# The sums over d in a recommendation kernel: one VectorE operation per tile in place of four GpSimd additions

### What is the reference?

```python
def cin_layer(h, h0, W, b):
    z = einsum('bhd,bmd->bhmd', h, h0).reshape(B, -1, D)
    return relu(einsum('oc,bcd->bod', W, z) + b[None, :, None])

y0 = cin_layer(e, e, W0, b0)                     # 128 outputs
next_hidden, direct0 = y0[:, :64], y0[:, 64:]
direct1 = cin_layer(next_hidden, e, W1, b1)      # 128 outputs
z = sum(concatenate([direct0, direct1], 1), -1)  # the sums over d
h = concatenate([z, dense_ctx], 1)               # 192 + 16
h = maximum(h @ W_top1 + b_top1, 0)
h = maximum(h @ W_top2 + b_top2, 0)
y = h @ W_top3
```

### Which lines change?

GpSimd's `sum_over_d`, with its buffer `sums` and its semaphore `halved`, goes. VectorE gets a `sum_over_d` of one `tensor_reduce` that sums both layers of a tile, called at the same step of the loop.

```diff
         @block.gpsimd
-            def sum_over_d(t):
-                pool.wait_ge(y1_out, t + 1)
-                pool.wait_ge(y0_out, 3 * (t + 1))
-                n = COLS // 2
-                src, to = relus[:, t % 2, :, :], sums[:, :, 0:n]
-                while n > BT:
-                    halved_so_far[0] += 1
-                    pool.tensor_tensor(to, src[:, :, 0:n], src[:, :, n:2 * n], ALU.add).then_inc(halved, 1)
-                    pool.wait_ge(halved, halved_so_far[0])
-                    src, n = to, n // 2
-                    to = sums[:, :, 0:n]
-                pool.tensor_tensor(feats[:, :, t * BT:(t + 1) * BT], src[:, :, 0:n], src[:, :, n:2 * n], ALU.add)\
-                    .then_inc(feat_made, 1)
...
-                    if t and p == P_SUM:
-                        sum_over_d(t - 1)
...
         @block.vector
+            def sum_over_d(t):
+                dve.wait_ge(y1_out, t + 1)
+                dve.wait_ge(y0_out, 3 * (t + 1))
+                nc.vector.tensor_reduce(feats[:, :, t * BT:(t + 1) * BT],
+                                        relus[:, t % 2, :, :].rearrange("p l (d b) -> p l b d", d=D),
+                                        mybir.AxisListType.X, ALU.add).then_inc(feat_made, 1)
...
                     if t + 2 < NT and p == PREPARE[t][P_T]:
                         transpose_parts(t + 2)
+                    if t and p == P_SUM:
+                        sum_over_d(t - 1)
                     if t == NT - 1 and p == P_SUM:
                         last_sum(0)
```

More of the change, by code:

```diff
@@ L229, in dlrm_cin_program @@
         relus = sb("relus", [128, 2, 2, COLS], f32)
-        sums = sb("sums", [128, 2, COLS // 2], f32)
         feats = sb("feats", [128, 2, B], f32)
@@ L289, in dlrm_cin_program @@
         y1_out = sem("y1_out")
-        halved = sem("halved")
         feat_made = sem("feat_made")
@@ L409, in lookup @@
                                                                   axis=0)).then_inc(gathered[t], 16)
-            def sum_over_d(t):
-                pool.wait_ge(y1_out, t + 1)
-                pool.wait_ge(y0_out, 3 * (t + 1))
-                n = COLS // 2
-                src, to = relus[:, t % 2, :, :], sums[:, :, 0:n]
-                while n > BT:
-                    halved_so_far[0] += 1
-                    pool.tensor_tensor(to, src[:, :, 0:n], src[:, :, n:2 * n], ALU.add).then_inc(halved, 1)
-                    pool.wait_ge(halved, halved_so_far[0])
-                    src, n = to, n // 2
-                    to = sums[:, :, 0:n]
-                pool.tensor_tensor(feats[:, :, t * BT:(t + 1) * BT], src[:, :, 0:n], src[:, :, n:2 * n], ALU.add)\
-                    .then_inc(feat_made, 1)
-            halved_so_far = [0]
             pool.wait_ge(idx_made, 1)
```

### What did one profiled run look like?

One profiled execution on the slowest core, in us unless ns is written; L12 is line 12 of the kernel. 1 busy time (PEld: TensorE's weight loads), 2 busy tenths in 40 slices (PEclk: granted clock), 3 DMA queues, 4 the chain that ended last, 5 costly groups with the idle time before them and its releaser, 6 DMA issues.

```text
span 300.6 us, 2387 instructions; the slowest of 8 cores (290.2 to 300.6 us)
## 1 busy us (share of the span) xinstructions
PE 214.9 (71%) x719; PEld 129.3 (43%) x719; DVE 243.4 (81%) x218; ACT 130.9 (44%) x169; POOL 182.4 (61%) x124
## 2 busy tenths in 40 slices
PE   0007530388998698869687969996699999569875
PEld 0003200155654454434353535543455776237654
DVE  3246110899999999999999999999699999699920
ACT  1142001554645174517452725471647663654312
POOL 4887773068678988898889781009800299309500
PEclk9999955587999889999999986999799999957995
DMA  6862792175871591059016900293018506200000
GB/s 146 265 162 60 186 307 49 53 246 60 261 269 5 163 381 42 6 187 382 17 6 221 360 4 0 72 392 112 1 56 315 209 0 203 78 0 0 0 0 0
DMA packets 23160, 39.66 MB, mean 132 GB/s; under 512 B 3571, under 2 KB 5380, under 8 KB 23020
## 3 DMA queue, kind: packets, MB, share of 16 engines
q1 hardware_dynamic: 20156, 38.42, 37.7%
q0 software_dynamic: 2560, 0.66, 4.4%
q10 hardware_dynamic: 432, 0.43, 0.6%
HBM read 36.31 MB, written 3.20 MB: 131 GB/s over the span
## 4 chain that ended last, share of the span: by engine, by line
DVE 33%; issue 22%; POOL 16%; PE 16%; DMA 7%; ACT 5%; another core or an unknown queue 1%; DVEq 0%; SPq 0%; ACTq 0%; POOLq 0%
DVE zl L348 17%; DVE z L757 12%; POOL rows L407 7%; POOL sums L419 6%; PE ps L506 3%; DMA rots<-copies 3%; POOL rest L336 3%; PE ps L508 3%; PE ps L507 3%; PE ps L497 3%; DMA rows<-tables,idx 2%; DMA copies<-rots 2%; DVE zp L757 2%; PE ps L547 1%; ACT rots L623 1%
## 5 line engine op out<-in xcount | busy, mean ns | idle before, releaser
L600 ACT ACTIVATE zh<-z 128x1024 fp32r<-128x1024 f32 (+2 forms) x84 | 85.6, 1022 | 96.5 <-DVE z L757 95.6
L407 POOL DMA_INDIRECT rows<-tables,idx x80 | 105.8, 1322 | 23.3 <-issue 18.8
L348 DVE TENSOR_TENSOR zl<-z,zh 128x1024 fp32r<-128x1024 f32 (+2 forms) x84 | 104.6, 1247 | 3.1 <-ACT zh L600 3.1
L506 PE MATMUL ps<-zh,w1l 128*128 128x512 f32 x104 | 51.4, 494 | 27.1 <-DVE zl L348 20.9
L419 POOL TENSOR_TENSOR sums<-relus 128x512 f32<-128x512 f32 x7 | 34.2, 4880 | 33.0 <-ACT relus L642 33.0
L497 PE MATMUL ps<-zp,w1p 128*128 128x512 f32 x96 | 47.1, 615 | 0.0
L508 PE MATMUL ps<-zh,w1h 128*128 128x512 f32 x104 | 44.0, 423 | 0.0
L507 PE MATMUL ps<-zl,w1h 128*128 128x512 f32 x104 | 43.8, 422 | 0.0
L506 PEld LDWEIGHTS ps<-zh,w1l 128*128 128x128 f32 x104 | 20.9, 201 | 52.3 <-DVE zl L348 34.6
L757 DVE TENSOR_TENSOR z<-rots,y 128x1024 f32<-128x1024 f32 x25 | 30.2, 1207 | 15.2 <-ACT y L632 15.2
L336 POOL TENSOR_TENSOR rest<-rows,parts 128x160 f32<-128x160 f32 x6 | 13.9, 2317 | 40.4 <-ACT parts L614 40.4
(11 more groups left out here) (60 smaller groups left out, 209.4 us busy)
## 6 DMA issues: line engine op xcount, KB each, us to landing
rots<-copies SPq DMA_DIRECT2D x16, 768.0 KB, 4.4
late_rots<-copies SPq DMA_DIRECT2D x16, 768.0 KB
late_rots<-copies SPq DMA_DIRECT2D x8, 512.0 KB
rots<-copies SPq DMA_DIRECT2D x8, 256.0 KB
copies<-rots SPq DMA_DIRECT2D x8, 234.0 KB
z<-w_split SPq DMA_DIRECT2D x1, 1280.0 KB
rows<-tables,idx POOLq DMA_INDIRECT x80
copies<-rots SPq DMA_DIRECT2D x8, 156.0 KB
```

Source lines behind the costliest of these rows:

```text
L348: eng.tensor_tensor(zl[0:r, k % NZH, 0:w, :], z[0:r, k % NZ, 0:w, :], zh[0:r, k % NZH, 0:w, :].bitcast(f32), ALU.subtract).then_inc(low_do ...
L407: pool.indirect_dma_start(rows[:, t, j * D:(j + 1) * D], None, tables, bass.IndirectOffsetOnAxis(ap=idx[:, t * PER_GROUP + j:t * PER_GROUP ...
L506: nc.tensor.matmul(acc, low[0:r, at, :], zh[0:r, k, c, :], start=start, stop=False)
L600: nc.scalar.activation(zh[0:r, k % NZH, 0:w, :], z[0:r, k % NZ, 0:w, :], ACT.Copy).then_inc(zh_made, 1)
```

### What were the times without the change?

| what | before |
|---|---|
| median of 3 runs (lowest to highest) | 304.29 us (302.3 to 307.13) |
| the profiled execution: time, span | 302.4 us, 300.6 us |
| spans of the 8 cores | 290.2 to 300.6 us |
| TensorE busy | 214.9 us, 71%, 719 instructions |
| VectorE busy | 243.4 us, 81%, 218 instructions |
| ScalarE busy | 130.9 us, 44%, 169 instructions |
| GpSimd busy | 182.4 us, 61%, 124 instructions |
| the chain that ended last, by engine | VectorE 33%, issue 22%, GpSimd 16%, TensorE 16%, DMA 7%, ScalarE 5% |

### Did it help?

New time over old: 1.0275, so slower.

The change makes the kernel slower: 312.15 us median of 4 runs (310.74 to 315.03) against 303.59 us median of 4 runs of the kernel before. Executions fall into a faster and a slower state, and by the runs of the faster one alone the ratio is 1.0275 with a 95% interval of 1.0174 to 1.0377. So the loss is clear of the noise, but whether it is over 2% isn't settled. The forecast was 305.8 us and no change by 2%.

The account below looks back on a forecast made before the run. VectorE was taken to bound the kernel where the change acts; +13 us of reductions less some 11 us returned gave at most +2 us, 305.8 us from 304.29, expected between 301.5 and 311.0.

Parts of the forecast that it names:

- seven reductions on VectorE: One added VectorE reduction of 128x1024 for each of the first seven tiles, 7 x 1.85 = 13 us in all.
- operations no longer slowed by GpSimd: VectorE operations beside GpSimd's additions: about 8 us back from four of seven tiles, under 1 us from the later sums.
- the wait for y, and the one behind it: Tile 6's iteration: VectorE waits 1.72 us for y while GpSimd's late sums hold ScalarE; with the wait behind, about 2 us go.
- new waits of VectorE: Waits added to VectorE's loop by the change: none forecast, as the sums' inputs are ready 7 to 12 us early.
- VectorE bounds the loop: From about 80 to 260 us VectorE works almost without a gap, so time added or removed there counts nearly in full.
- a reduction of twice the size: VectorE's reduction of 128x1024, estimated at 1.85 us from the last tile's 128x512 at 1009 ns.
- the additions had slowed VectorE's neighbouring operations: Four 128x1024 operations in the tile at 128 us lose 2.0 us; four of seven tiles alike, about 8 us.
- no new wait comes with the operation: At the added reductions: inputs are ready some 7 to 12 us before VectorE gets to them, so no added wait.
- GpSimd's saved time is off the path: Time GpSimd saves by losing its sums was claimed not to count towards the kernel's time.
- GpSimd held up in four more iterations: Strongest way to slower: GpSimd, idle longer before its subtractions, is held as where VectorE waited 2.49 us; about 315 us.

### Why was the forecast wrong: the engine that lost work was on the path?

The change moved the sums over d of seven tiles from four GpSimd additions to one VectorE reduction each. It was forecast to leave the time nearly where it was, at 305.8 us, and made 312.15 us of 303.59. The main cause is that GpSimd, once its additions were gone, was held up before two subtractions that ScalarE needs, so that VectorE came to wait for `zh`, the rounded high part of `z`, which ScalarE makes behind them. On core 0, whose span went from 290.2 to 299.0 us, these new waits are 6.7 of the 8.8 us:

| term | forecast | measured |
|---|---|---|
| seven reductions on VectorE | +13 us | +13.5 us |
| operations no longer slowed by GpSimd | -9 us | -9.1 us |
| the wait for y, and the one behind it | -2 us | -2.3 us |
| new waits of VectorE, for `zh` and for the split embeddings (`parts`) | 0 | +6.7 us |
| sum | +2 us | +8.8 us |

The measured reductions are the time from their start to that of the next operation, less that of the last tile's; the slowed time is the sum of what the wide operations take over 1.21 us, 11.7 us before and 2.6 after; the new waits are 3.49 + 0.74 us in one iteration and 2.50 us in another. VectorE's waits on core 0 (us in total, times, longest; from 66 to 290 us), before and then after the change:

```profile
DVE zl L348 <- ACT zh L600: 3.1, 2, 2.5
DVE z L757 <- ACT y L632: 1.7, 1, 1.7
```

```profile
DVE zl L346 <- ACT zh L580: 8.5, 3, 3.5
DVE ep L747 <- ACT parts L594: 0.7, 1, 0.7
```

The steps of the forecast, one by one:

- That VectorE bounds the loop, so that added time counts in full: right. With the reductions cut to a sixteenth of their values, which takes 12.6 us off VectorE, the kernel took 296.21 us, 15.9 us less than after the change.
- That a reduction of twice the size takes somewhat under twice the 1.01 us of the last tile's, 1.85 us: nearly right, 2.0 us.
- That the additions had slowed VectorE's neighbouring operations by 2.0 us a tile in four tiles, and that this and a little more comes back, some 9 us with the later sums: right. The multiplications of that place fell from 2.30 to 1.21 us. About 1.5 of the 9.1 us are owed to the subtractions, which slow VectorE less often after the change.
- That "no new wait comes with the operation" and that GpSimd's saved time is off the path: wrong, and this is the step that failed. The inputs of the sums were in time indeed. But GpSimd also makes the subtractions for which ScalarE waits, and ScalarE's next `zh` stands behind them. The additions had kept GpSimd busy until just before each subtraction. Without them it ran its lookups early, asked for its next operation, a lookup or the subtraction, while VectorE worked back to back on operands in SBUF, and was held for 5.9 to 13.9 us at a time. In 25 of the 36 cases on the eight cores from 66 us on, the hold lasted until VectorE itself stopped for want of `zh`. The waits that the forecast put at nothing came to 6.7 us on core 0, and on core 2, the slowest, two of them were of 6 us.

Three changes to the kernels show that hold to be the cause. With the subtractions made by VectorE in both kernels, the change cost 3.8 us on cores 4 to 7 (median span) in place of 8.8, and with it VectorE no longer waited for `zh` in the loop; the kernel as a whole took 355.7 and 318.61 us there, with and without the change, because cores 1 and 3 started late. With the additions put back on GpSimd beside the reductions, their result unused, the new waits vanished on all cores but one, which kept one of 2.5 us; the kernel took 312.57 us all the same, as the additions slowed VectorE again. With the change made for four tiles alone, whose reductions add 7.7 us on core 0 while 8.6 us of slowed operations come back, the kernel still took 312.51 us, against 303.26. The forecast had named GpSimd held up in four more iterations, at about 315 us, as its strongest way to slower, and gave a loss of over 2% a chance of 0.16. The mechanism was that one, in two iterations on most cores and three on core 2; what the forecast got wrong was the weight. One row of the kernel before showed what to ask: VectorE waiting 2.49 us for `zh`, in the first iteration in which GpSimd had no lookups left and had been idle for 21 us before its subtraction, which then took 8.59 us. GpSimd's row on core 1 (start us, us, operation; in brackets the idle time before it and what ended it):

```profile
203.19 8.59 POOL L336 TENSOR_TENSOR rest<-rows,parts 128x160 f32<-128x160 f32 x1 [21.44 <-ACT parts L614]
```

On core 2 of the same kernel such a subtraction took 8.58 us in the first iteration of the loop too, behind 5.04 us of idle time. Since the change leaves GpSimd idle before more of its subtractions, these rows were a picture of what followed, as is seen now.

The page "SBUF — State Buffer" of the Trainium skill, section "Who interferes with whom", says that a VectorE instruction with two SBUF inputs contends with a GpSimd instruction that reads SBUF, and that one with at most one SBUF input, outside the two-port modes, doesn't. The traces agree: after the change, on core 2, a lookup held since 91.24 us ended 0.90 us after an operation with one input in PSUM began. The page's summary for kernel authors also says that the later of the two is blocked until the other's instruction is finished. Here the measurement differs, and it decides: one addition of the kernel before was held for 17.09 us, across 14 VectorE operations in a row:

```profile
238.48 17.09 POOL L419 TENSOR_TENSOR sums<-relus 128x512 f32<-128x512 f32 x1 [20.41 <-ACT relus L642]
```

What stays open: why GpSimd gets its turn between two VectorE operations in some stretches (108.87 us on core 1 before the change, 1.82 us) and not in others that look the same (98.71 us on core 2 after it, 13.80 us). The traces show how it goes with idle time. Of the first subtractions of a tile in the two kernels, on all cores from 66 us on, none was held that followed 4.4 us of idleness or less; of four that followed 5.0 to 5.7 us one was; all six that followed 6.4 us were, for 8.58 us; of sixteen that followed 18 us or more, fourteen were. That is a pattern and not a cause. Open too is why cores 1 and 3 start so late when the subtractions are off GpSimd.

### What carries over to other kernels?

Taking work off an engine that is "off the path" moves the rest of that engine's work in time. Ask which of its remaining results somebody waits for, and in what stretch of the busy engine's work it will now come to them. Here a single odd row of the profile of before, in the one stretch that already looked as more of them would look after the change, was better evidence than the rows of the usual stretch. When VectorE runs without a gap on SBUF operands, keep short GpSimd work that others wait for out of that time, or give it to VectorE: the two subtractions took 0.41 and 0.32 us there, and with them there cores 4 to 7 of the changed kernel went from 299.5 to 290.2 us. Then look at all cores: cores 1 and 3 started so late that the kernel took 355.7 us.

### What did the hardware show that had not been expected?

- A GpSimd operation can be held over many VectorE operations, not one: 13.80 us for a lookup of 0.94 us, 8.59 us for a subtraction of 0.60 us. All 59 holds of over 5 us in the two kernels (all cores, from 66 to 290 us) ended within 1.3 us of VectorE going idle or beginning an operation with an operand in PSUM. In the other kernels they also ended as it began a transposition or a reduction, which have one input, and 13 of them right behind its own short subtraction. Two lookups that began during a reduction took 0.94 and 0.95 us.
- The lookups on GpSimd are held in the same way as its arithmetic, though they do no arithmetic: 13.80 us in place of 0.94.
- With the subtractions moved and the change, GpSimd of core 1 issued its lookups without a pause until 110 us, and the core was late: from 56 to 116 us it moved 13 GB/s, against 185 GB/s in the kernel before. The transfers were not asked for, as SyncE's queue waited 70.8 us for ScalarE's `rots`; and TensorE stood idle for up to 16.1 us at a time without a wait that the profile shows. So the low rate is a sign of the delay, and its cause is open. Cores 0, 2 and 4 to 7 of the same execution were not delayed so. The rows (us, busy of each engine, granted clock, DMA share, GB/s), first with the subtractions moved, then before:

```profile
56.00:116.00 60.00, 19.92 (x44) 11.01 (x43) 17.39 (x18) 5.89 (x8) 43.10 (x41) 0.59 0.15 13
```

```profile
56.00:116.00 60.00, 51.46 (x159) 30.62 (x159) 59.70 (x53) 32.52 (x42) 44.30 (x31) 0.89 0.61 185
```
